# One f32 product in place of three f16 products in an expert's second layer and the layer behind it

## The chip, the cores and the metric

The kernel runs as one program on the 8 cores of one Trainium2 chip, each core on its own tokens; nothing is exchanged between them. The metric is device time in microseconds (us) of the slowest core. Engines: PE is TensorE, whose weight loads are told apart as PEld; DVE is VectorE; ACT is ScalarE; POOL is GpSimd; SP is SyncE.

## What is computed

```python
mod = (silu(c) @ wmod).reshape(4, 6, 1, 128)             # shifts, scales, gates of each batch
h = layernorm(x) * (1 + ca) + sa
x = x + ga * minGRU_block(h)                             # silu layers, Wz and Wh, scan over tokens, Wo
h = layernorm(x) * (1 + cb) + sb
# FFN part, on each core 2 experts with 256 tokens each:
xa  = layernorm(h, g, b) @ attn_w + attn_b + h
up  = gelu(xa @ w1[e] + b1[e])                           # 128 -> 512
y   = up @ w2[e] + b2[e]                                 # 512 -> 128, "second expert layer"
out = gelu(y @ next_w + next_b)                          # "last layer"
x = x + gb * out
```

All arrays are f32. Each core makes 512 output tokens (of up to 1024 that the scan runs over).

## The kernel before

Activations lie transposed: channels on the 128 partitions, tokens along the free side. A hidden layer of 512 channels is four planes (j = 0 to 3). **Three products**: PE multiplies f16 operands. To keep f32 accuracy, a weight w is split into `w_hi` (64 w rounded to f16, by ACT) and `w_lo` (the remainder, by DVE, `split_lo`, L544), and an activation v into `v_hi` and `v_lo`; the product is w_hi v_hi + w_lo v_hi + w_hi v_lo, accumulated in PSUM in f32. The factor 64 is taken out with `scale=UNSCALE` by whatever reads PSUM. A few small products were already f32 on both sides (L1041, L1132, L1146, L1154, L962): the trace has two weight loads and two matmul records for each of these calls. The transposes (L925, L1046, L1066, L1115) are f32 too, with one record each.

**Order of the work.** Each engine has one instruction list written out by hand, and semaphores join them. The front loads and splits the weights and makes the input planes; the middle (40 to 72 us) is a dense row of products for Wz and Wh in four groups of tokens; the tail works on three parts of the 512 tokens, `PARTS`: part 0 with 256 tokens (expert 0), parts 1 and 2 with 128 tokens each (expert 1). For each part p the tail goes:

- `output_block` (Wo), `turn_h2` (transpose), `attention` (three products), `attention_turn` (transpose), and ACT and DVE make `xa_hi` (L451) and `xa_lo` (L691);
- `expand_high` and `expand_low` (L1078, L1079, L1086): 4 planes, three products each, into `up_bank`; ACT's `expanded` (L459) makes `up` with Gelu, in f32;
- `up_hi` is a copy of `up` in f16 made by DVE (`up_high`, L706) for the ten pairs in `HIGH_ON_DVE`, and by ACT, as a second Gelu, for the other two; `up_lo` comes from DVE (L710) or POOL (L330);
- `contract_high` (L1096, two products for each plane) and `contract_low` (L1101, one) fill `down_bank`, 4 planes deep; ACT makes `y_hi` (L465) and then DVE `y_lo` (L691);
- `next_high` (L1120, two products) and `next_low` (L1125, one) fill `next_bank`; ACT's `next_gelu` (L472) makes g; DVE's `residual2` (L728) adds the transposed residual, which `turn_x1` (L1115) put into the same bank, and the result is stored by SP (parts 0 and 1) or by ACT's queue (part 2, L535).

The last instructions of ACT in the list are: xin(1, 1 to 3), y_hi(0), the four Gelus of part 2, next_gelu(0), y_hi(1), y_hi(2), next_gelu(1), next_gelu(2). Part 2 uses the banks of part 0 again, so `turn_x1(2)` waits until `residual2(0)` is done.

Of the kernel before, what the change touches and what calls it, by code (L numbers as in the profile page):

```python
# [47 lines left out]

HIGH_ON_DVE = ((0, 0), (0, 1), (0, 2), (1, 0), (1, 1), (1, 2), (1, 3), (2, 0), (2, 1), (2, 2))
# [28 lines left out]
def build_program():  # L78
# [12 lines left out]
    with ExitStack() as ctx:  # L91
# [26 lines left out]
        w_hi = {n: sb(f"{n}_hi", [P, b, c], F16) for n, (b, c) in WEIGHTS.items()}  # L118
        w_lo = {n: sb(f"{n}_lo", [P, b, c], F16) for n, (b, c) in WEIGHTS.items()}
# [43 lines left out]
        up_hi, up_lo = sb("up_hi", [P, J, N], F16), sb("up_lo", [P, J, N], F16)  # L163
        y_hi, y_lo = sb("y_hi", [P, N], F16), sb("y_lo", [P, N], F16)
# [7 lines left out]
        s_w_hi = {n: sem(f"s_hi_{n}") for n in WEIGHTS}  # L172
        s_w_lo = {n: sem(f"s_lo_{n}") for n in WEIGHTS}
# [31 lines left out]
        s_act_up_hi, s_dve_up_hi = sem("s_act_up_hi"), sem("s_dve_up_hi")  # L205
        s_up_lo = [[sem(f"s_up_lo_{p}_{j}") for j in range(J)] for p in range(len(PARTS))]
        s_dn_psum, s_y_hi, s_y_lo = sem("s_dn_psum"), sem("s_y_hi"), sem("s_y_lo")
# [41 lines left out]

        def up_hi_made(p, j):  # L250

            if (p, j) in HIGH_ON_DVE:
                return s_dve_up_hi, HIGH_ON_DVE.index((p, j)) + 1
            planes = [(q, k) for q in range(len(PARTS)) for k in range(J) if (q, k) not in HIGH_ON_DVE]
            return s_act_up_hi, planes.index((p, j)) + 1

        def up_made(p, j):

            return up_hi_made(p, j) if (p, j) in HIGH_ON_DVE else (s_up[p], j + 1)

# [39 lines left out]
        def _(pool):  # L300
# [26 lines left out]
            def up_low(p, j):  # L327
                at = part_cols(p)
                pool.wait_ge(*up_made(p, j))
                nc.gpsimd.tensor_tensor(up_lo[:, j, at], up[:, j, at], up_hi[:, j, at], ALU.subtract).then_inc(s_up_lo[p][j], 1)  # L330

# [54 lines left out]
            up_low(0, 0)  # L386
            up_low(0, 3)
            up_low(1, 0)
            for j in range(2, 4):
                up_low(1, j)  # L390
            up_low(2, 0)
        @block.scalar
        def _(act):
# [60 lines left out]
            def expanded(p, planes=range(J)):  # L454
                for j in planes:
                    act.wait_ge(s_up_psum, J * p + (j + 1 if p != 1 else 2 * (j // 2 + 1)))
                    at = part_cols(p)
                    for dst, made in ((up, s_up[p]),) if (p, j) in HIGH_ON_DVE else ((up_hi, s_act_up_hi), (up, s_up[p])):
                        nc.scalar.activation(dst[:, j, at], up_bank[p][j], ACT.Gelu, scale=UNSCALE,  # L459
                                             bias=cols[:, C_EB1 + J * expert(p) + j:C_EB1 + J * expert(p) + j + 1]  # L460
                                             ).then_inc(made, 1)

            def expert_high(p):
                act.wait_ge(s_dn_psum, p + 1)
                nc.scalar.activation(y_hi[:, part_cols(p)], down_bank[p][:, 0:width(p)], ACT.Copy, scale=UNSCALE  # L465
                                     ).then_inc(s_y_hi, 1)

            def next_gelu(p):
# [3 lines left out]
                nc.scalar.activation(g[:, part_cols(p)], next_bank[p][:, 0:width(p)], ACT.Gelu, scale=UNSCALE,  # L472
# [15 lines left out]
            for n in ("up0", "dn0", "wn", "up1", "dn1"):  # L488
                split_hi(n)
# [37 lines left out]
            expert_high(0)  # L527
            expanded(2)
            next_gelu(0)
            expert_high(1)  # L530
            expert_high(2)
# [6 lines left out]
        def _(dve):  # L538
# [162 lines left out]
            def expert_low(p):  # L701
                psum_low(down_bank[p], UNSCALE, y_hi, y_lo, s_y_hi, p, s_y_lo)

            def up_high(p, j):
                dve.wait_ge(s_up[p], j + 1)
                nc.vector.tensor_copy(up_hi[:, j, part_cols(p)], up[:, j, part_cols(p)]).then_inc(s_dve_up_hi, 1)  # L706

            def up_low(p, j):
                dve.wait_ge(*up_made(p, j))
                nc.vector.tensor_tensor(up_lo[:, j, part_cols(p)], up[:, j, part_cols(p)], up_hi[:, j, part_cols(p)],  # L710
                                        ALU.subtract).then_inc(s_up_lo[p][j], 1)

# [91 lines left out]
            for n in ("up0", "dn0", "wn", "up1", "dn1", "wa"):  # L804
                split_lo(n)
# [102 lines left out]
        def _(pe):  # L908
# [180 lines left out]
            def contract_high(p, j):  # L1089
                n = f"dn{expert(p)}"  # L1090
                if p < LAST and j == 0:
                    pe.wait_ge(s_up[p], 1 + p)
# [215 lines left out]
```

## Time and profile before

| | |
|---|---|
| time of three runs | 92.64 us median, 92.0 lowest, 94.3 highest |
| span of the profiled execution | 91.0 us (core 2, the slowest; the cores lie between 88.7 and 91.0) |
| median less this span | 1.6 us (the lowest run: 1.0 us) |
| DVE, ACT, POOL busy, of the span | 77%, 50%, 37% |
| HBM read | 5.13 MB, in the first 26 us |

For the profiled execution only the span from the first to the last instruction is known; the times of the runs also hold what lies around it. Engine busy times are sums over overlapping records for pipelined matmuls, so starts of successive matmuls tell more than their durations: a record's duration holds the way through the array too.

### The profile page before, as it was taken

The page shows a single profiled execution, that of the slowest core. Times are in us where ns is not written, and L with a number is a line of the kernel's source. Part 1 is how long each engine was busy: PE and PEld are TensorE (multiplying, and loading weights), DVE is VectorE, ACT ScalarE, POOL GpSimd, SP SyncE. Part 2 cuts the span into 40 slices and gives each one's busy share as a digit, 9 for nine tenths or more (in the row PEclk, how much of TensorE's full clock was granted, in tenths as well). Part 3 has the DMA queues.
Part 4 walks back from the last instruction along what each step waited for, and adds up shares of the span by engine and source line. Part 5 has one row for each costly group of instructions (what it writes and reads, how often), then busy time and mean ns, then how long its engine had stood idle before and what let it go on. Part 6 is the DMA issues. An engine that isn't in the chain of part 4 may idle for free.

```text
span 91.0 us, 2141 instructions; the slowest of 8 cores (88.7 to 91.0 us)
## 1 busy us (share of the span) xinstructions
PE 77.3 (85%) x607; PEld 50.7 (56%) x607; DVE 70.0 (77%) x188; ACT 45.5 (50%) x107; POOL 33.3 (37%) x53
## 2 busy tenths in 40 slices
PE   1956699899993099999999999999999957899960
PEld 0313346444440043444445888899999934688830
DVE  2454966899999999984787802997999999779951
ACT  4204420799999500598000373148247841568940
POOL 4035277158989800000000000053416655755500
PEclk9999555999999975999999999999999999579999
DMA  0689999895000000000000000000000000000011
GB/s 10 133 201 242 229 322 346 230 311 209 25 0 4 0 7 0 0 0 0 0 0 0 0 7 0 0 4 4 7 0 7 0 0 0 4 0 7 4 58 58
DMA packets 3467, 5.52 MB, mean 61 GB/s; under 512 B 512, under 2 KB 1792, under 8 KB 3456
## 3 DMA queue, kind: packets, MB, share of 16 engines
q1 hardware_dynamic: 3312, 5.33, 21.0%
q8 instruction: 5, 0.08, 0.4%
q10 hardware_dynamic: 144, 0.07, 0.2%
q14 instruction: 6, 0.05, 0.2%
HBM read 5.13 MB, written 0.26 MB: 59 GB/s over the span
## 4 chain that ended last, share of the span: by engine, by line
PE 56%; DVE 17%; issue 11%; DMA 7%; ACT 3%; SPq 3%; DVEq 0%; ACTq 0%
PE bank L915 11%; PE bank L911 11%; PE bank L912 11%; DMA wmod_sb<-wmod 7%; DVE xin_hi L594 4%; PE bank L939 3%; PE bank L943 3%; PE bank L1096 2%; DVE wz_lo L544 2%; PE bank L1146 2%; DVE hs L622 2%; PE bank L1078 2%; DVE bb L604 2%; PE bank L1086 1%; PE bank L1101 1%
## 5 line engine op out<-in xcount | busy, mean ns | idle before, releaser
L324 POOL TENSOR_TENSOR s_lo<-wh_raw,s_hi 128x128 f16<-128x128 f32 (+1 forms) x10 | 6.1, 606 | 33.4 <-ACT s_hi L443 33.4
L915 PE MATMUL bank<-xin_lo,wz_hi 128*128 128x128 f16 (+2 forms) x64 | 16.6, 284 | 0.0
L911 PE MATMUL bank<-xin_hi,wz_hi 128*128 128x128 f16 (+2 forms) x64 | 16.6, 284 | 0.0
L912 PE MATMUL bank<-xin_hi,wz_lo 128*128 128x128 f16 (+2 forms) x64 | 16.4, 281 | 0.0
L911 PE MATMUL bank<-xin_hi,wh_hi 128*128 128x128 f16 (+2 forms) x64 | 15.9, 272 | 0.0
L915 PE MATMUL bank<-xin_lo,wh_hi 128*128 128x128 f16 (+2 forms) x64 | 15.9, 272 | 0.0
L912 PE MATMUL bank<-xin_hi,wh_lo 128*128 128x128 f16 (+2 forms) x64 | 15.9, 272 | 0.0
L430 ACT ACTIVATE z<-bank,cols_sb 128x128 f32<-128x128 f32 (+2 forms) x16 | 7.6, 473 | 10.9 <-PE bank L915 10.9
L604 DVE SCALAR_TENSOR_TENSOR bb<-bank,bh,z 128x128 f32<-128x128 f32 (+2 forms) x16 | 7.5, 468 | 7.2 <-PE bank L915 7.2
L311 POOL TENSOR_TENSOR rstd<-var_eps,minus_half 128x2 f32<-128x2 f32 (+1 forms) x10 | 7.1, 715 | 10.2 <-DVE var_eps L563 10.2
L443 ACT ACTIVATE s_hi<-wh_raw 128x128 f16<-128x128 f32 (+1 forms) x12 | 4.0, 345 | 7.9 <-DVE wh_raw L630 7.9
L912 PEld LDWEIGHTS bank<-xin_hi,wz_lo 128*128 128x128 f16 x64 | 6.4, 100 | 2.5 <-issue 0.8
L911 PEld LDWEIGHTS bank<-xin_hi,wz_hi 128*128 128x128 f16 x64 | 6.4, 100 | 2.5 <-issue 0.5
L915 PEld LDWEIGHTS bank<-xin_lo,wz_hi 128*128 128x128 f16 x64 | 6.4, 100 | 2.5 <-issue 0.8
L432 ACT ACTIVATE a<-bank,minus_bz 128x128 f32<-128x128 f32 (+2 forms) x16 | 7.6, 474 | 0.0
L912 PEld LDWEIGHTS bank<-xin_hi,wh_lo 128*128 128x128 f16 x64 | 6.3, 98 | 2.1
L911 PEld LDWEIGHTS bank<-xin_hi,wh_hi 128*128 128x128 f16 x64 | 6.3, 98 | 2.1
L915 PEld LDWEIGHTS bank<-xin_lo,wh_hi 128*128 128x128 f16 x64 | 6.3, 98 | 2.1
L318 POOL TENSOR_TENSOR xin_lo<-xin,xin_hi 128x512 f16<-128x512 f32 x4 | 5.8, 1458 | 3.4 <-DVE xin_hi L594 3.4
L920 PE MATMUL bank<-zeros 128*128 128x512 f16 x10 | 4.2, 575 | 1.9 <-DVE zeros L762 1.9
L544 DVE SCALAR_TENSOR_TENSOR wz_lo<-wz_raw,wz_hi 128x512 f16<-128x512 f32 x4 | 5.5, 1402 | 0.0
L622 DVE TENSOR_TENSOR_SCAN hs<-a,bb 128x512 f32<-128x512 f32 x4 | 4.9, 1225 | 0.7 <-DVE bb L604 0.5
(155 smaller groups left out, 181.9 us busy)
## 6 DMA issues: line engine op xcount, KB each, us to landing
wz_raw<-wz SPq DMA_DIRECT2D x2, 512.0 KB, 8.4
wh_raw<-wh SPq DMA_DIRECT2D x2, 512.0 KB, 11.6
w_raw<-w SPq DMA_DIRECT2D x2, 256.0 KB, 5.5
up_raw<-up SPq DMA_DIRECT2D x2, 256.0 KB, 10.8
dn_raw<-dn SPq DMA_DIRECT2D x2, 256.0 KB, 10.9
x_all<-x SPq DMA_DIRECT2D x2, 128.0 KB, 3.0
x_all<-x SPq DMA_DIRECT2D x1, 256.0 KB, 5.8
wmod_sb<-wmod SPq DMA_DIRECT2D x1, 256.0 KB, 6.0
```

What stands on the lines that cost most here:

```text
L311: nc.gpsimd.tensor_tensor(rstd[n][:, at], var_eps[n][:, at], minus_half[:, 0:len(tiles)], ALU.pow).then_inc(s_rstd[n], 1)
L318: nc.gpsimd.tensor_tensor(xin_lo[:, j, at], xin_plane(half, j), xin_hi[:, j, at], ALU.subtract).then_inc(s_xin_lo, 1)
L324: nc.gpsimd.tensor_tensor(s_lo[:, j, at], s32[:, j, at], s_hi[:, j, at], ALU.subtract).then_inc(s_s_lo[p][j], 1)
L430: nc.scalar.activation(z[:, j, at], gate_bank(grp, j), ACT.Sigmoid, scale=UNSCALE, bias=cols[:, C_BZ + j:C_BZ + j + 1]).then_inc(s_z, 1)
L432: nc.scalar.activation(a[:, j, at], gate_bank(grp, j), ACT.Sigmoid, scale=-UNSCALE, bias=minus_bz[:, j:j + 1]).then_inc(s_a, 1)
L544: nc.vector.scalar_tensor_tensor(out=w_lo[n][:, at], in0=(source or raw[n])[:, at], scalar=WSCALE, in1=w_hi[n][:, at], op0=ALU.mult, op1=A ...
L604: nc.vector.scalar_tensor_tensor(out=bb[:, j, at], in0=hidden_bank(grp, j), scalar=bh64[:, j:j + 1], in1=z[:, j, at], op0=ALU.add, op1=ALU ...
L622: nc.vector.tensor_tensor_scan(hs[:, j, GROUPS[grp]], a[:, j, at], bb[:, j, at], state, ALU.mult, ALU.add).then_inc(s_scan, 1)
L911: nc.tensor.matmul(psum, w_hi[n][:, block, w_cols], v_hi, start=first, stop=False)
L912: nc.tensor.matmul(psum, w_lo[n][:, block, w_cols], v_hi, start=False, stop=False)
L915: return nc.tensor.matmul(psum, w_hi[n][:, block, w_cols], v_lo, start=False, stop=final)
L920: nc.tensor.matmul(psum[:], zeros[:, 0:P], zeros[:], start=True, stop=True)
```

## The change

The weights of the second expert layer (`dn0`, `dn1`) and of the last layer (`wn`) are no longer split. `contract(p, j)` multiplies `raw["dn"]` with `up`, both f32, in one call for each plane, and `next_layer(p)` does so with `raw["wn"]` and `y`. Gone are: ACT's and DVE's splits of these three weights; all of `up_hi` and `up_lo`; `y_hi` and `y_lo`, of which one f32 copy `y` by ACT is left; the scale of `next_gelu`. The instruction lists of the tail are written anew.

```diff
+WHOLE = ("dn0", "dn1", "wn")
...
-            up_low(0, 0)
-            up_low(0, 3)
-            up_low(1, 0)
-            for j in range(2, 4):
-                up_low(1, j)
-            up_low(2, 0)
...
-                    for dst, made in ((up, s_up[p]),) if (p, j) in HIGH_ON_DVE else ((up_hi, s_act_up_hi), (up, s_up[p])):
-                        nc.scalar.activation(dst[:, j, at], up_bank[p][j], ACT.Gelu, scale=UNSCALE,
...
+                    nc.scalar.activation(up[:, j, at], up_bank[p][j], ACT.Gelu, scale=UNSCALE,
...
+            def expert_out(p):
                 act.wait_ge(s_dn_psum, p + 1)
+                nc.scalar.activation(y[:, part_cols(p)], down_bank[p][:, 0:width(p)], ACT.Copy).then_inc(s_y, 1)
...
-            for n in ("up0", "dn0", "wn", "up1", "dn1"):
+            for n in ("up0", "up1"):
                 split_hi(n)
...
-            up_high(0, 0)
             variance3(2)
-            up_high(0, 1)
             turned2_low(2)
-            up_low(0, 1)
             attended_low(1)
             attended(2)
-            up_high(0, 2)
-            up_low(0, 2)
-            up_high(1, 0)
             attended_low(2)
-            for j in range(1, 4):
-                up_high(1, j)
-            up_low(1, 1)
-            expert_low(0)
-            for j in range(3):
-                up_high(2, j)
-            for j in range(1, 4):
-                up_low(2, j)
             residual2(0)
-            expert_low(1)
-            expert_low(2)
...
+            def contract(p, j):
+
+                if j == 0:
+                    pe.wait_ge(s_raw[f"dn{expert(p)}"][0], 16)
+                pe.wait_ge(s_up[p], max(j, p if p < LAST else 0) + 1)
+                mm = nc.tensor.matmul(down_bank[p][:, 0:width(p)], raw[f"dn{expert(p)}"][:, j], up[:, j, part_cols(p)],
+                                      start=j == 0, stop=j == J - 1)
...
+                nc.tensor.matmul(next_bank[p][:, 0:width(p)], raw["wn"][:, 0], y[:, part_cols(p)], start=True, stop=True
                                  ).then_inc(s_next_psum, 1)
...
             for j in range(2, 4):
-                contract_high(0, j)
-            for j in range(J):
-                contract_low(0, j)
+                contract(0, j)
             expand_high(2, 0)
             expand_low(2, 0)
             expand_high(2, 1)
-            contract_high(1, 0)
             expand_low(2, 1)
...
+            for j in range(J):
+                contract(1, j)
+            next_layer(0)
             for j in range(2):
...
+                contract(2, j)
+            turn_x1(1)
             for j in range(2, 4):
...
+                contract(2, j)
+            next_layer(1)
             turn_x1(2)
...
+            next_layer(2)
```

## Rows read from the trace of the kernel before

**Rows 1.** The profile's page: span, engines, and the granted clock in 40 slices.

```profile
span 91.0 us, 2141 instructions; the slowest of 8 cores (88.7 to 91.0 us)
...
PE 77.3 (85%) x607; PEld 50.7 (56%) x607; DVE 70.0 (77%) x188; ACT 45.5 (50%) x107; POOL 33.3 (37%) x53
...
PEclk9999555999999975999999999999999999579999
```

**Rows 2.** Busy time in two stretches (start:end, length, busy us (count), clock, DMA).

```profile
77.60:80.90 3.30, 3.23 (x17) 2.43 (x18) 2.68 (x14) 1.54 (x6) 1.98 (x4) 0.50 0.00 0
84.30:86.20 1.90, 1.90 (x29) 1.63 (x27) 1.90 (x8) 1.89 (x8) 1.33 (x3) 1.00 0.02 4
```

**Rows 3.** PE's instructions in order of time (start, us, engine, line, operands), the tail.

```profile
80.93 0.29 PE L1096 MATMUL bank<-up_hi,dn_hi 128*128 128x256 f16 x1
...
81.55 0.39 PE L1115 MATMUL bank<-ident,x 128*128 128x128 f32 x2
81.78 0.22 PE L1078 MATMUL bank<-xa_hi,up_hi 128*128 128x128 f16 x1
81.84 0.22 PE L1079 MATMUL bank<-xa_hi,up_lo 128*128 128x128 f16 x1
...
82.92 0.27 PE L1096 MATMUL bank<-up_hi,dn_lo 128*128 128x256 f16 x1
83.03 0.82 PE L1101 MATMUL bank<-up_lo,dn_hi 128*128 128x256 f16 x4
...
85.44 0.22 PE L1096 MATMUL bank<-up_hi,dn_lo 128*128 128x128 f16 x1
85.57 0.22 PE L1096 MATMUL bank<-up_hi,dn_hi 128*128 128x128 f16 x1
...
86.34 0.55 PE L1101 MATMUL bank<-up_lo,dn_hi 128*128 128x128 f16 x3
...
87.80 0.22 PE L1125 MATMUL bank<-y_lo,wn_hi 128*128 128x128 f16 x1
```

**Rows 4.** The same view of PE and PEld, around f32 products in other stages.

```profile
10.75 0.85 PE L1146 MATMUL bank<-wmod_sb,silu_wide 128*128 128x384 f32 x1
11.39 0.21 PE L1147 MATMUL bank<-silu_c,wmod_sb 128*128 128x1 f32 x1
...
72.90 0.30 PEld L1041 LDWEIGHTS bank<-xg,ident 128*128 128x128 f32 x2
72.93 0.46 PE L1041 MATMUL bank<-xg,ident 128*128 128x128 f32 x2
73.12 0.10 PEld L1028 LDWEIGHTS bank<-wo_hi,s_hi 128*128 128x128 f16 x1
73.23 0.22 PE L1028 MATMUL bank<-wo_hi,s_hi 128*128 128x128 f16 x1
```

**Rows 5.** The same view of DVE and ACT in the tail.

```profile
82.92 0.88 ACT L459 ACTIVATE xin<-bank,cols_sb 128x128 f32<-128x128 f32 x3
...
85.49 0.92 DVE L710 TENSOR_TENSOR up_lo<-xin,up_hi 128x128 f16<-128x128 f32 x3
...
86.98 0.28 ACT L465 ACTIVATE y_hi<-bank 128x128 f16<-128x128 f32 x1 [0.66 <-PE bank L1101]
87.36 0.29 DVE L691 SCALAR_TENSOR_TENSOR y_lo<-bank,y_hi 128x128 f16<-128x128 f32 x1 [0.36 <-ACT y_hi L465]
88.11 0.37 ACT L472 ACTIVATE g<-bank,next_bias 128x128 f32<-128x128 f32 x1 [0.27 <-PE bank L1125]
```

**Rows 6.** The same view of PE and DVE in the front, with idle time and releaser.

```profile
31.81 0.46 PE L962 MATMUL bank<-wa_raw,mean_weights 128*128 128x128 f32 x2 [3.72 <-DVE wa_raw L797]
...
37.76 0.68 DVE L544 SCALAR_TENSOR_TENSOR dn_lo<-dn_raw,dn_hi 128x512 f16<-128x512 f32 x1
...
41.91 0.75 DVE L604 SCALAR_TENSOR_TENSOR bb<-bank,bh,z 128x512 f32<-128x512 f32 x1 [1.26 <-PE bank L915]
```

**Rows 7.** One core's span and mean granted clock, of the list of cores.

```profile
core 5: 88.7 us, clock 0.980
```

More of the change, by code:

```diff
@@ L162, in build_program @@
         up = xin
-        up_hi, up_lo = sb("up_hi", [P, J, N], F16), sb("up_lo", [P, J, N], F16)
-        y_hi, y_lo = sb("y_hi", [P, N], F16), sb("y_lo", [P, N], F16)
+        y = sb("y", [P, N])
         g, result = sb("g", [P, N]), sb("result", [P, N])
@@ L171, in build_program @@
         s_raw = {n: [sem(f"s_raw_{n}_{k}") for k in range(2 if n in ("wz", "wh") else 1)] for n in WEIGHTS}
-        s_w_hi = {n: sem(f"s_hi_{n}") for n in WEIGHTS}
-        s_w_lo = {n: sem(f"s_lo_{n}") for n in WEIGHTS}
+        s_w_hi = {n: sem(f"s_hi_{n}") for n in WEIGHTS if n not in WHOLE}
+        s_w_lo = {n: sem(f"s_lo_{n}") for n in WEIGHTS if n not in WHOLE}
         s_stored, s_last_stored = sem("s_stored"), sem("s_last_stored")
@@ L204, in build_program @@
         s_up = [sem(f"s_up_{p}") for p in range(len(PARTS))]
-        s_act_up_hi, s_dve_up_hi = sem("s_act_up_hi"), sem("s_dve_up_hi")
-        s_up_lo = [[sem(f"s_up_lo_{p}_{j}") for j in range(J)] for p in range(len(PARTS))]
-        s_dn_psum, s_y_hi, s_y_lo = sem("s_dn_psum"), sem("s_y_hi"), sem("s_y_lo")
+        s_dn_psum, s_y = sem("s_dn_psum"), sem("s_y")
         s_next_psum, s_g, s_out = sem("s_next_psum"), sem("s_g"), sem("s_out")
@@ L471, in next_gelu @@
                     act.wait_ge(s_next_bias, 1)
-                nc.scalar.activation(g[:, part_cols(p)], next_bank[p][:, 0:width(p)], ACT.Gelu, scale=UNSCALE,
+                nc.scalar.activation(g[:, part_cols(p)], next_bank[p][:, 0:width(p)], ACT.Gelu,
                                      bias=next_bias[:, expert(p):expert(p) + 1]).then_inc(s_g, 1)
@@ L1087, in expand_low @@
                                      start=False, stop=final).then_inc(s_up_psum, 1)
[L1089 to L1092, printed above, removed]
-                if j or (p, j) in HIGH_ON_DVE or p == LAST:
-                    pe.wait_ge(*up_hi_made(p, j))
-                for w in (w_hi, w_lo):
-                    nc.tensor.matmul(down_bank[p][:, 0:width(p)], w[n][:, j], up_hi[:, j, part_cols(p)],
-                                     start=j == 0 and w is w_hi, stop=False)
-            def contract_low(p, j):
-                pe.wait_ge(s_up_lo[p][j], 1)
-                mm = nc.tensor.matmul(down_bank[p][:, 0:width(p)], w_hi[f"dn{expert(p)}"][:, j], up_lo[:, j, part_cols(p)],
-                                      start=False, stop=j == J - 1)
+            def contract(p, j):
[4 more added lines that the diff above has]
+                                      start=j == 0, stop=j == J - 1)
                 if j == J - 1:
@@ L1115, in turn_x1, with next_layer @@
                     nc.tensor.transpose(next_bank[p][:, at:at + P], x1[:, i], ident[:])
-            def next_high(p):
-                pe.wait_ge(s_y_hi, p + 1)
-                for w in (w_hi, w_lo):
-                    nc.tensor.matmul(next_bank[p][:, 0:width(p)], w["wn"][:, 0], y_hi[:, part_cols(p)], start=w is w_hi,
-                                     stop=False)
-            def next_low(p):
-                pe.wait_ge(s_y_lo, p + 1)
-                nc.tensor.matmul(next_bank[p][:, 0:width(p)], w_hi["wn"][:, 0], y_lo[:, part_cols(p)], start=False, stop=True
+            def next_layer(p):
+                pe.wait_ge(s_y, p + 1)
+                if p == 1:
+                    pe.wait_ge(s_up[1], J)
+                nc.tensor.matmul(next_bank[p][:, 0:width(p)], raw["wn"][:, 0], y[:, part_cols(p)], start=True, stop=True
                                  ).then_inc(s_next_psum, 1)
             def next_bias_product():
-                pe.wait_ge(s_w_lo["wo"], 1)
+                pe.wait_ge(s_raw["wn"][0], 16)
                 pe.wait_ge(s_b, J)
@@ L1217, in _ @@
             for j in range(2, 4):
-                contract_high(0, j)
-            for j in range(J):
-                contract_low(0, j)
+                contract(0, j)
             expand_high(2, 0)
```

57 lines of the change are left out of this document (8 added, 49 removed).

## The prediction, made before the kernel was run

> **What bounds the kernel now.** I read the page first, then the busy time by stretch, then the order of time of each engine from 72 us on. The page [rows 1] shows PE busy for 85% of a span of 91.0 us and, in the row of the granted clock, 5s near the end. The stretches [rows 2] give that dip its place: on core 2, the slowest, the clock is 0.50 (the 1.2 GHz level) from 77.6 to 80.9 us, and 1.00 (2.4 GHz) behind it. The change's first product stands at 80.93 [rows 3], so nothing of it can move that dip. Core 5, without the dip, ends 2.3 us earlier [rows 7].
>
> Behind it PE is full, but DVE and ACT are too: from 84.3 to 86.2 us, 1.90, 1.90 and 1.89 of 1.90 us [rows 2]. In order of time [rows 3] one sees both at work: where operands are ready, narrow products (128 columns) start 0.056 us apart (81.78 to 81.84) and wide ones (256) 0.11 us apart (82.92 to 83.03). Elsewhere gaps stand between them: 0.13 us from 85.44 to 85.57; the four wide `up_lo` products last 0.82 us, where four at 0.11 and the way through the array are 0.60; the last three `up_lo` products at 86.34 wait for DVE's three L710 (85.49, 0.92 us [rows 5]). So the tail is PE's, stretched by waits for parts.
>
> **The front.** ACT loses three splits and DVE three (twice 0.68 us for dn and a short one for wn, [rows 6]). I cost this at nothing. PE's one long wait, 3.72 us at 31.81, is for `wa_raw` by DVE, ahead of all of these in its list; and DVE, behind its splits, idles 1.26 us before its first L604 at 41.91 because PE isn't there yet. The cover is PE's own row of products; without it the gain would be at most the 1.6 us of DVE's splits. `next_bias_product` waits for less; it stands behind other work at 72.8 us, so nothing.
>
> **What an f32 call costs.** Two loads and two records for each. At 1.2 GHz a record of 384 columns takes 0.64 us to the next start (10.75 to 11.39 [rows 4]), which is two column times for each column. At 2.4 GHz the second record of L1041 (128 columns) starts at 73.12, when the next load may begin, and the next product at 73.23: 0.11 us, again two column times (256 / 2.4 GHz = 0.107). So a narrow call is 0.21 us against 0.167 for three f16 products, and a wide call, which no row shows at full clock, 0.43 us against 0.33. Bounds for the wide call: 0.21 (were it one column time; the rows exclude it nearly) and 0.85 (all at 1.2 GHz). I take 0.43, from the 384-column row halved for the clock.
>
> The two loads of L1041 start at 72.90 and last 0.30 together, so each takes 0.11 us, and the first record streams while the second load goes on. In a row of calls loads and records then run side by side, each at 0.11 us. Alone, the call took 0.30 us from 72.93 to 73.23: 0.085 more than 0.214. I take the hidden value, since the twelve `contract` calls stand in rows of two to four and their f32 weights wait for nothing.
>
> The Trainium skill says, in "TensorE: Matmul & The Clock Gate", section "Weight-path perf modes", that the fast weight load isn't given to FP32 weights. The trace agrees in that f32 loads have records of 0.19 us and f16 ones of 0.10. If that load shows in each call, the sum is that of the first rival below; if it hides, my own.
>
> **The sum for PE, 80.93 to the end of the second expert layer.** Before, the last `contract_low` leaves at 86.78 (0.17 us before its record's end at 86.89), so 5.85 us. Its work: 12 wide products of `contract` and 3 of `next`, 15 x 0.11 = 1.65; 24 narrow, 24 x 0.056 = 1.34; and the rest, which stays: attention(2) 3 x 0.056 = 0.17, the two transposes of turn_x1(0) 0.23 (81.55 to 81.78 [rows 3]), 24 narrow products of `expand` 1.34, attention_turn(2) 0.11, turn_x1(1) 0.11, together 1.96. That is 4.95 us, so 0.90 us are gaps. After: 1.96 + 4 wide calls 1.71 + 8 narrow 1.71 + the wide `next_layer(0)` 0.43 = 5.81 us. **PE pays 0.86 us and gets 0.90 us of gaps back**, if no new wait comes. I looked for one, call by call:
> - contract(0, 0) and (0, 1) delay attention(2) by about 0.4 us, to 81.8; DVE's attended(2) moves from 81.83 to 82.2, xa_hi(2) to 83.1, and xa_lo(2) is ready at 83.75. PE comes to expand_high(2, 0) at 83.8 (83.71 before). Tight, but no wait.
> - ACT makes xin(1, 1 to 3) in 0.26 us each [rows 5], up to 84.1, then y(0) and xin(2, 0 to 3), up to 85.5. PE needs up(1, 3) at 85.1, y(0) at 85.3, up(2, 0) at 85.75. No wait.
> - next_gelu(0) moves from 85.68 to about 86.0, since `next_layer(0)` leaves later. Queued behind it on ACT is y(1), ready at 86.65 and so for PE at 86.76; PE arrives at 86.74. Nothing to speak of.
> - turn_x1(2) waits for residual2(0), which DVE now ends at 87.05; y(2) comes later than that.
> - The twelve DVE and POOL remainders and ten casts that are gone leave DVE with little in this stretch; nothing on the path is theirs but attended_low and attended, which come no sooner, since PE or ACT releases them.
>
> **The last hop.** Before: y_hi(2) at 86.98, then DVE's y_lo at 87.36, then L1125 at 87.80 and the Gelu at 88.11 [rows 3, 5]: 1.13 us from y_hi to Gelu. After: y(2) at about 87.0 (86.74 + 0.17 + 0.09), 0.28 us long, 0.11 to the first f32 load at 87.39, 0.22 for two loads, 0.275 for the second record, 0.09 to ACT: Gelu(2) at 87.97, so 0.10 us less in the hop and 0.04 from PE. What follows (residual, store) is the same. next_gelu(1), ahead of it on ACT, starts at 87.35 and is out of the way.
>
> Net: -0.14 us, span 90.9 us. The median of the runs lies 1.64 us above the profiled span, so the median comes out at **92.5 us**: no change. A core whose dip still lasts when `contract(0, 0)` comes isn't worse off: the dip ends at its time, whatever is multiplied in it.
>
> **Rivals.**
> 1. *PE becomes the bound with its weight loads in the open (slower).* For it: PE has no gap left after the change, each f32 load takes as long as the narrow record that should hide it (0.11 and 0.11), and the only call at full clock that I can time cost 0.30 us. Against: the record that hides it is at least as long, and the two transposes at 81.55, also f32 but with one record each, take 0.11 us apiece, loads included. Price: 12 + 3 calls x 0.085 = 1.28, less 0.14: +1.1 us, 93.7. It decides from 0.01 us exposed per call on, since nothing is slack. Chance 0.20.
> 2. *A second stretch at low clock falls into the f32 row (slower).* The dip of rows 2 has 3.3 us for 1.65 us of work; one more such gives +1.6, 94.2 us, and with some of rival 1 over 2%. Against: PE is fuller behind 80.9 than before. Chance 0.06.
> 3. *f32 records cost less than I take, so that ACT bounds the tail (faster).* With half the columns' time the PE path shrinks by 2.1 us; ACT, as full as PE from 84.3 to 86.2 [rows 2], then allows the Gelu(2) some 1.2 us sooner: 91.3. Rows 4 speak against it. Chance 0.05.
> 4. *The change does not do what it says in the tail, but its lighter front does something:* fewer ACT and DVE splits between 28 and 40 us start the middle earlier, up to 1.6 us: 90.9. Rows 6 speak against it. Chance 0.03.
>
> **Numbers.** My forecast has 0.66. Its own range is 91.9 to 93.1 (0.3 us of waits in one direction, a share of the 0.9 us of gaps in the other, and a spread of 0.6 us between the two lower runs before). To hold 8 in 10 with rival 1: 91.5 to 93.7. 2% is 1.85 us, about what a measurement of this kernel tells from no change: faster by that 0.04 (rivals 3 and 4, with the spread of the runs), slower by that 0.07 (rival 2 with part of rival 1, or loads that are exposed twice per call), within 0.89.
>
> **What the profile of the changed kernel would show.** Right: two records for each of the fifteen calls, 0.107 us apart in the narrow ones and 0.213 in the wide; PE without a gap from 80.9 to 86.7; about 0.66 us between the end of y(2) and Gelu(2) start; DVE half empty from 83 on. Wrong: starts of 0.15 us or more between narrow records (rival 1); clock 0.50 behind 82 us (rival 2); PE waiting for ACT's y or up (rival 3, or a wait I missed); PE's wait at 31.8 shorter (rival 4).

## The result, and the profile after

The changed kernel takes 93.41 us (median of 20 runs, 92.87 to 94.73) against 93.18 us (20 runs, 92.0 to 94.61) of the kernel before on the same chip: a ratio of 1.0073, 95% interval 1.0038 to 1.0108. That is 0.7% slower, or 0.68 us with an interval from 0.35 to 1.01 us. Ratios here and below leave out executions in which the cores of one die show a lower granted clock and take longer, and so the ratio is more than the two medians over all runs, 0.23 us apart, would give. The forecast was no change, 92.5 us, 0.14 us less than before. The time lies outside the forecast's own range (91.9 to 93.1) and inside the wider one that makes room for rival 1 (91.5 to 93.7); the sign is wrong.

The page of the changed kernel, with span, engines and granted clock as in [rows 1]:

```profile
span 92.0 us, 2034 instructions; the slowest of 8 cores (89.3 to 92.0 us)
...
PE 78.7 (86%) x592; PEld 52.4 (57%) x592; DVE 63.3 (69%) x166; ACT 43.7 (47%) x102; POOL 30.6 (33%) x47
...
PEclk9999999999999859999999999999999995559999
```

DVE has 6.7 us less to do and ACT 1.8, PE 1.4 us more. Whole spans are poor witnesses for 0.7 us, since the eight cores of one execution come to the tail up to 2.1 us apart (their bias products stand at 70.63 to 72.78 us in the changed kernel). Three stretches repeat much better and carry the rest of this text: from the bias product (`next_bias_product`, the last thing that PE does before the work on the columns starts) to the first product with dn; from there to the end of the last dn record; and from there to the start of the last Gelu.

The tail on PE, on core 5, which keeps its clock at 1.00 there, in order of time (start, us, engine, line, operands; to be held against [rows 3]):

```profile
71.49 0.28 PE L1066 MATMUL bank<-cols_sb,wn_raw 128*128 128x2 f32 x2
...
78.89 1.10 PE L1039 MATMUL bank<-xin,dn_raw 128*128 128x256 f32 x4
79.82 0.22 PE L1001 MATMUL bank<-wa_hi,h2T_hi 128*128 128x128 f16 x1
...
81.02 1.08 PE L1039 MATMUL bank<-xin,dn_raw 128*128 128x256 f32 x4
81.94 0.22 PE L1023 MATMUL bank<-xa_hi,up_hi 128*128 128x128 f16 x1
...
82.61 1.11 PE L1039 MATMUL bank<-xin,dn_raw 128*128 128x128 f32 x8
83.55 0.60 PE L1059 MATMUL bank<-y,wn_raw 128*128 128x256 f32 x2
83.99 0.61 PE L1039 MATMUL bank<-xin,dn_raw 128*128 128x128 f32 x4
84.43 0.27 PE L1053 MATMUL bank<-ident,x 128*128 128x128 f32 x1
84.54 0.61 PE L1039 MATMUL bank<-xin,dn_raw 128*128 128x128 f32 x4
85.47 0.46 PE L1059 MATMUL bank<-y,wn_raw 128*128 128x128 f32 x2 [0.32 <-ACT y L439]
```

The reader sees two records for each call, as forecast, and PE with hardly a gap from 78.89 to the last dn record. The two waits that the sum did not hold are ahead of 78.89 and at 85.47.

The same three stretches on the kernel before's core 5, which has no low clock either: 6.99, 6.02 and 1.23 us. After: 7.40, 6.26 and 1.32 us. So the change costs 0.41 + 0.24 + 0.09 = 0.74 us on this core, and more than half of it stands ahead of the first product that the change touches. That this is near the 0.68 us of the runs is chance: most cores, the slowest among them, have a stretch of low clock there and lose less, as follows.

**Ahead of the first dn product.** DVE on core 5 of the kernel before, in order of time, idle time and its cause in brackets:

```profile
76.03 0.14 DVE L563 TENSOR_SCALAR var_eps<-mean_var 128x1 f32<-128x1 f32 x1
76.09 0.34 DVE L660 SCALAR_TENSOR_TENSOR u<-bank,mean_var,mod_rows 128x128 f32<-128x128 f32 x1
...
77.75 0.35 DVE L684 SCALAR_TENSOR_TENSOR xa<-bank,rstd,h_biased 128x128 f32<-128x128 f32 x1
```

The same of the changed kernel:

```profile
76.02 0.14 DVE L536 TENSOR_SCALAR var_eps<-mean_var 128x1 f32<-128x1 f32 x1
76.31 0.35 DVE L633 SCALAR_TENSOR_TENSOR u<-bank,mean_var,mod_rows 128x128 f32<-128x128 f32 x1 [0.16 <-issue]
...
78.15 0.35 DVE L657 SCALAR_TENSOR_TENSOR xa<-bank,rstd,h_biased 128x128 f32<-128x128 f32 x1 [0.18 <-POOL rstd L296]
```

Up to 76.02 the two agree to 0.02 us. Then `centred2(2)` starts 0.22 us late. The bracket says "issue": DVE waits for nothing that the profile shows. Everything behind it is late by that, and `attended(1)` by 0.40 us, so `contract(0, 0)` as well. DVE's code here is the same in both kernels; what differs is that three weight splits are gone from its list 36 us earlier.

On cores whose clock falls here, the late start costs nothing. The six cores of the kernel before with 3.4 us of low clock take 7.84 to 8.18 us from the bias product to the first dn product, the four such cores of the changed kernel 7.93 to 8.12; with 6.8 us of low clock it is 8.32 and 8.35 to 8.36. DVE is as late there (`centred2(2)` starts 0.30 us behind `var_eps` on core 2), but from the first product of `expand_high(0, 0)` on PE has no gap to lose at 1.2 GHz. Busy time of the engines and PEclk, core 2, from that product to the first dn product, before and then after:

```profile
77.67:80.93 3.26, 3.26 (x17) 2.40 (x18) 2.64 (x13) 1.50 (x6) 1.94 (x5) 0.50 0.00 0
77.31:80.47 3.16, 3.15 (x17) 2.32 (x18) 2.29 (x11) 1.42 (x6) 1.99 (x4) 0.52 0.01 3
```

So on core 2, the slowest one before, the change costs only what the tail behind the first dn product loses: 5.95 to 6.19 us and 1.22 to 1.32, 0.34 us in all.

**In the last hop.** The chain of waits of the changed kernel, core 5 (start, us, what):

```profile
83.72 0.45 PE bank L1059 x2
84.16 0.02 issue
84.19 0.02 ACTq L442
84.20 0.32 issue
84.52 0.02 ACTq L444
84.54 0.04 issue
84.58 0.04 ACT g L445
84.62 0.33 issue
84.95 0.28 ACT y L439
85.23 0.24 issue
85.47 0.47 PE bank L1059 x2
```

`ACTq L442` is `next_gelu(0)`'s wait for PE, met at 84.19; the next instruction of the list, a wait that has long been met, comes 0.32 us later. So the Gelu starts 0.42 us behind the f32 record that releases it, y(1) stands behind it, and `next_layer(1)` on PE waits for y(1).

### The profile page after: what moved, and what is told of

Its sections match the earlier page's. It is cut to its first block, busy times and chain, and to the rows that moved or that the text cites. A ratio compares the mean times of both kernels' runs of the same rounds, so it can differ in the third digit from the quotient of the medians.

```text
span 92.0 us, 2034 instructions; the slowest of 8 cores (89.3 to 92.0 us)
## 1 busy us (share of the span) xinstructions
PE 78.7 (86%) x592; PEld 52.4 (57%) x592; DVE 63.3 (69%) x166; ACT 43.7 (47%) x102; POOL 30.6 (33%) x47
## 4 chain that ended last, share of the span: by engine, by line
PE 63%; DVE 14%; DMA 7%; issue 6%; ACT 4%; SPq 3%; DVEq 0%; ACTq 0%
PE bank L856 13%; PE bank L857 13%; PE bank L860 13%; DMA wmod_sb<-wmod 7%; PE bank L1039 4%; DVE xin_hi L567 4%; DVE wz_lo L517 3%; PE bank L884 3%; PE bank L888 2%; ACT hs L388 2%; PE bank L1080 2%; PE bank L1023 2%; PE bank L1031 1%; PE bank L1024 1%; SPq L261 1%
## 5 line engine op out<-in xcount | busy, mean ns | idle before, releaser
L433 ACT ACTIVATE xin<-bank,cols_sb 128x128 f32<-128x128 f32 (+1 forms) x12 | 4.2, 403 | 3.5 <-PE bank L1031 3.5
```

What stands on the lines that cost most here:

```text
L433: nc.scalar.activation(up[:, j, at], up_bank[p][j], ACT.Gelu, scale=UNSCALE, bias=cols[:, C_EB1 + J * expert(p) + j:C_EB1 + J * expert(p) ...
```

## The experiments

Theory 1, after the result: the f32 calls cost PE more than the gaps give back, because the first weight load of each row of calls shows. Theory 2: the rest is no arithmetic at all, but instructions that arrive late at certain places of an engine's list, and the change has moved those places. Rivals: waits of the new dataflow (y(1) behind the Gelu, PE's order, the raw weights' wait), and the low clock.

### One half of the change at a time

`next_only` is the kernel before with the last layer alone in f32:

```diff
-            next_high(1)
+            next_layer(1)
...
-            next_low(1)
-            next_high(2)
-            next_low(2)
+            next_layer(2)
```

> Only the last layer (next_layer) goes to f32; the second expert layer keeps its three f16 products. Measure: the clean tail, from the first product of the second expert layer to the start of the last Gelu, on cores whose clock is 1.00 all through it (7.16 to 7.25 us before, 7.50 to 7.59 after the change). My theory (the loss comes from the first f32 weight load of each row of calls, from a Gelu of part 0 that starts 0.3 us late because more f32 calls stand behind next_layer(0), and from what queues behind it): here f16 products stand behind next_layer(0), so the Gelu of part 0 starts 0.1 us after its record's end, and the tail is 7.1 us, 0.1 shorter than before. Rival (f32 columns on PE are the whole loss, and the last layer has its share of it): the tail is 7.3 us or longer. Time: theory 0.999 of before, rival 1.002.

`contract_only` is the changed kernel with the last layer back in three f16 products:

```diff
-WHOLE = ("dn0", "dn1", "wn")
+WHOLE = ("dn0", "dn1")
...
-            next_layer(2)
+            next_low(1)
+            next_high(2)
+            next_low(2)
```

> Only the second expert layer goes to f32; the last layer keeps y_hi, y_lo and three f16 products. My theory: the three exposed first loads (0.2 us) stay, the hop y_hi, y_lo, product is as long as before (1.22 us from the end of the last dn record to the last Gelu); whether the Gelu of part 0 is late tells the two causes of its lateness apart: if it is late because f32 calls stand behind, in PE's list, a product whose end it waits for, it is late here too (0.4 us behind its record's end), though its own product is f16; if the f32 form of its own product is the cause, it starts 0.15 us behind it as before. Tail 7.45 us in the second case, 7.6 in the first. Rival (PE columns alone): 7.4. Time: 1.005 of before.

Measured: `next_only` 1.0001 (0.9957 to 1.0046), from the first dn product to the last Gelu 7.02 us on its core without low clock, 0.23 less than before's 7.25. `contract_only` 0.9985 (0.9941 to 1.003), 7.38 us, 0.13 more. Their sum would be a gain of 0.10; together they lose 0.33 (7.58). Two things can explain the difference. Each half alone draws on the same gaps of PE, which can be filled only once; that is argued, not shown. And neither half alone has the late instruction of the last hop; with the wn split still in ACT's list, the chain of waits of `contract_only` reads at that place:

```profile
85.39 0.02 issue
85.41 0.02 ACTq L442
85.42 0.04 issue
85.46 0.02 ACTq L444
```

0.04 us, where the changed kernel has 0.32. `next_only` came out as expected. `contract_only` did not: its tail is 0.07 us under the 7.45 expected, nearer to the rival's 7.4, and 1.005 in time lies outside the interval; that rival (PE's columns alone) is not refuted by this run. But why is `next_only` not faster by its 0.23 us? Its bias product stands 7.19 us ahead of the first dn product, 0.20 more than before, and `contract_only`'s 7.22. Both have an "issue" gap on DVE too, each at another instruction. DVE of `contract_only`, core 5:

```profile
77.20 0.15 DVE L536 TENSOR_SCALAR var_eps<-mean_var 128x1 f32<-128x1 f32 x1 [0.16 <-issue]
```

and of the kernel `next_fill` below, whose DVE list is that of `next_only`:

```profile
76.17 0.29 DVE L552 BATCH_NORM_STATS2 stats<-h 128x6 f32<-128x128 f32 x1 [0.21 <-issue]
```

With none, one and two of the three splits left ahead in the list, the gap sits at `centred2(2)`, at the `var_eps` one instruction ahead, and at the `stats` ahead of that. Counted in the traces, with the waits as entries of their own, the late one is the same entry each time: the 316th of DVE's list, on all eight cores. It is `centred2(2)` itself in the changed kernel, the wait ahead of `var_eps` in `contract_only`, and the wait ahead of `stats` in `next_only` and `next_fill`. In the kernel before it is a wait that comes while DVE is busy with 0.34 us of work, so that its lateness costs nothing.

### The waits of the last hop

`turn_early` puts the second transpose of the residual right behind `next_layer(0)`, to see whether what PE does behind it delays the Gelu:

```diff
             next_layer(0)
-            for j in range(2):
-                contract(2, j)
             turn_x1(1)
-            for j in range(2, 4):
+            for j in range(J):
                 contract(2, j)
```

> The changed kernel with turn_x1(1) directly behind next_layer(0) in PE's list, ahead of contract(2, 0) and (2, 1). In the changed kernel the Gelu of part 0 starts 0.43 us behind the end of its product's record and 0.15 us behind the start of turn_x1(1) on all cores looked at. If its release hangs on the f32 calls between the two, it starts about 0.1 us behind its record's end here and the clean tail is 7.3 us. If it has nothing to do with what stands behind the product, it is 0.43 us late again and the tail stays 7.5 to 7.6 us.

One run, 94.42 us; the hop is 1.33 us as in the changed kernel, and the wait of 0.33 us stands at the same `ACTq` line. PE's order is not the cause. (One run says nothing of the time.)

`y1_first` sets y(1) ahead of the Gelu on ACT and drops the second wait of `next_layer(1)`:

```diff
-            next_gelu(0)
             expert_out(1)
+            next_gelu(0)
...
-                if p == 1:
-                    pe.wait_ge(s_up[1], J)
```

> The changed kernel with y(1) ahead of the Gelu of part 0 in ACT's list, and next_layer(1) waiting for y alone (turn_x1(1) ahead of it has already waited for up). My theory: y(1) starts 0.9 us sooner, next_layer(1) follows the last contract call without a wait, but turn_x1(2) still waits for residual2(0), which hangs on the late Gelu of part 0; tail 7.5 us, 0.05 to 0.1 shorter than with the change alone. Rival (ACT's order is the whole of the last hop's loss): tail 7.3 us. Rival (PE's columns are all): no difference, 7.55 us. Time: 1.006 of before, against 1.0073 with the change alone.

Measured 0.9995 (0.995 to 1.0041). The hop falls from 1.32 to 1.06 to 1.08 us. But the gap is not gone: the 0.32 us now stand ahead of y(1), which is what holds that place of ACT's list now, and do less harm there. The tail is 7.27 to 7.29 us: the expected 7.5 and 1.006 are missed, and the number of the rival that puts the whole loss of the hop on ACT's order (7.3) is met. The place of the gap says why: the order matters because it decides what stands at the late entry, the 188th of ACT's list in both kernels. ACT, core 5:

```profile
82.46 1.14 ACT L433 ACTIVATE xin<-bank,cols_sb 128x128 f32<-128x128 f32 x4
84.07 0.28 ACT L439 ACTIVATE y<-bank 128x128 f32<-128x128 f32 x1 [0.47 <-PE bank L1039]
84.29 0.47 ACT L445 ACTIVATE g<-bank,next_bias 128x256 f32<-128x256 f32 x1
```

### One instruction more on ScalarE, 55 us earlier

`pad_act` adds an instruction of 128x1 elements that nothing waits for; `after_again` is the changed kernel itself, beside it on the same chip.

```diff
             for n in ("up0", "up1"):
                 split_hi(n)
+            nc.scalar.activation(pad_out[:], minus_half[:, 0:1], ACT.Copy)
```

> The changed kernel with one more ACT instruction (128x1, into a tile of its own) at 30 us, where ACT idles for 6 us. In the changed kernel and in y1_first alike, 0.32 us pass on ACT between the semaphore wait that stands behind xin(2, 3) in its list and whatever instruction comes next (a second wait in one, the copy y(1) in the other); elsewhere it is 0.04 to 0.05 us. Theory A: the gap hangs on the place in ACT's instruction list (the instruction behind that wait isn't there yet when the wait ends). Then one more instruction ahead moves the gap off the wait, the Gelu of part 0 starts 0.15 us behind its record's end instead of 0.43, the last hop is 1.05 to 1.1 us and the clean tail 7.25 to 7.3. Theory B: the gap comes from a wait for an f32 product, or from a wait that blocks long; then nothing changes: 0.43, 1.32 and 7.5 us. Time: A 1.004 of before, B 1.007.

> The changed kernel once more, beside the next three on one chip: 1.005 to 1.010 of before; its clean tail 7.50 to 7.59 us, of which 6.19 to 6.27 to the end of the last dn record and 1.32 from there to the last Gelu, as in its first profile.

In `after_again` the hop is 1.33 us, in `pad_act` 1.06 to 1.08 us on all eight cores. ACT of `pad_act`, core 5:

```profile
85.97 0.47 ACT L446 ACTIVATE g<-bank,next_bias 128x256 f32<-128x256 f32 x1 [0.69 <-PE bank L1061]
86.34 0.27 ACT L440 ACTIVATE y<-bank 128x128 f32<-128x128 f32 x1
86.91 0.28 ACT L440 ACTIVATE y<-bank 128x128 f32<-128x128 f32 x1 [0.30 <-PE bank L1041]
```

The piece of PE in its chain of waits, `next_layer(0)`, ends at 85.81, so the Gelu starts 0.16 us behind it, where it was 0.42 (84.16 to 84.58) in the changed kernel. One idle instruction shifts the list by one place: the 188th entry is now `next_gelu(0)`'s wait for PE, which would stand idle anyway, and 0.26 us of the tail go. The time as a whole does not resolve it: 0.999 (0.9938 to 1.0042) for `pad_act`, 0.9966 (0.991 to 1.0022) for `after_again`. That second interval does not meet the 1.0038 to 1.0108 of the first comparison. So the ratio of whole runs moves by about 1% from chip to chip, for the same two kernels (the mean span of a core on this chip is 90.54 us for the changed kernel and 90.51 for the kernel before), while the three stretches repeat within 0.1 us at full clock. What follows is judged by the stretches first.

### No low clock

In both kernels PE stands idle for about half of 73.5 to 76.2 us, and on most cores the clock then falls to 0.50. (Core 5 of the kernel before idles as much, busy for 1.59 us of 73.0 to 75.7, and keeps its clock; what else decides isn't shown.) Nineteen products of zeros with 256 columns, into a bank that is free there, fill the idle time:

```diff
+            def filler(count):
+                for _ in range(count):
+                    nc.tensor.matmul(bank[0][:, SLOT:N], zeros[:, 0:P], zeros[:, 0:SLOT], start=True, stop=True)
...
+            filler(3)
             attention_turn(0)
+            filler(3)
             turn_h2(1)
+            filler(3)
             expand_high(0, 0)
```

> The kernel before with 19 f16 products of zeros (256 columns, into the free half of a PSUM bank), 3 to 5 of them ahead of each of the five waits in which PE idles from 73.5 to 77.6 us. On 7 of 8 cores of the kernel before, the clock falls to 0.50 for 3.4 or 6.8 us between 74.4 and 81.4. If PE's idling brings that fall, it is gone here on most cores, and the span of the slowest core is 1.0 to 1.7 us shorter: 0.985 of before. If the fall has another cause, nothing changes, or 1.002 for the filler's own time.

> The changed kernel with the same 19 products. If the fall of the clock goes, what is left between this and before_fill is the clean tail: 0.34 us, 0.4%. Theory (the change costs 0.34 us in a clean tail and 0.5 us more where the low clock reaches into it): the ratio of this to before is that of before_fill plus 0.004. Rival (the cost of the change comes mostly from the low clock): this is as fast as before_fill.

Busy time of the engines, PEclk, DMA share and GB/s in two stretches, core 2 of the kernel before:

```profile
73.50:76.20 2.70, 1.36 (x17) 0.91 (x15) 2.70 (x14) 0.67 (x3) 1.76 (x3) 1.00 0.00 0
76.20:82.30 6.10, 5.49 (x38) 4.14 (x39) 4.89 (x24) 3.35 (x10) 3.18 (x7) 0.72 0.00 1
```

and of `before_fill`:

```profile
73.50:76.20 2.70, 2.48 (x27) 1.70 (x26) 2.70 (x15) 0.51 (x2) 1.34 (x3) 1.00 0.00 0
76.20:82.30 6.10, 6.06 (x59) 4.44 (x60) 5.87 (x27) 4.69 (x15) 4.14 (x8) 1.00 0.01 4
```

PE is busy for 2.48 us in place of 1.36, and the clock stays at 1.00. So it does through the tail on all sixteen cores of the two kernels. `before_fill` takes 0.9852 (0.9773 to 0.9931), `after_fill` 0.9908 (0.9853 to 0.9963). The loss of the change is still there, and now on every core alike: 7.38 to 7.40, 6.26 to 6.27 and 1.31 to 1.33 us against 6.97 to 7.01, 5.94 to 6.00 and 1.22 to 1.23. That is 0.40 + 0.30 + 0.10 = 0.80 us; the mean span of a core says 90.24 against 89.43, 0.81 +- 0.35 us (95%). The low clock isn't what makes the change slower: it hides the first of the three losses.

It does add to it where it lasts. On two cores of the changed kernel it reaches into the f32 calls:

```profile
80.70:82.40 1.70, 1.70 (x5) 1.15 (x5) 0.29 (x1) 0.95 (x3) 0.01 (x1) 0.50 0.00 0
```

(core 4, busy time in a stretch as above). There the tail from the first dn product takes 8.43 us, against 7.90 on the core of the kernel before whose low clock lasts as long: 0.53 us more, where cores at full clock have 0.33.

### The missing instructions on VectorE

`fill_pad_dve` is `after_fill` with three instructions of 128x1 elements in the place of the three splits:

```diff
             split_lo("wo", wo_gated)
+            for k in range(3):
+                dve.wait_ge(s_bias, 2)
+                nc.vector.tensor_copy(pad_dve[:, k:k + 1], cols[:, C_G:C_G + 1])
```

> The changed kernel with the 19 zero products in TensorE's waits, and with three small DVE instructions (128x1 copies, each behind a wait that has long been met) where the change took out three weight splits, at about 40 us. Theory A, the 0.41 us that the changed kernel loses from its bias product to its first product with dn (7.39 against 6.99 in the filled kernels) hangs on the place of an instruction in DVE's list: with the three back, it is 7.0 to 7.05, the gap in front of centred2(2) on DVE is under 0.05, and the time is 0.4 us under that of the changed kernel with filler, a ratio of about 0.987. Rival B, it is what the f32 product waits for or a transfer: 7.38 to 7.40 as before, ratio 0.991. Rival C, half of each (the gap on DVE goes, 0.2 us is left by the product's two waits): 7.2, ratio 0.989. By all three the stretch from the first dn product to the last Gelu stays at 7.58.

From the bias product to the first dn product it takes 6.94 to 6.97 us on all eight cores, in place of 7.38 to 7.40. DVE, core 5, at the place of the gap:

```profile
76.31 0.14 DVE L537 TENSOR_SCALAR var_eps<-mean_var 128x1 f32<-128x1 f32 x1
76.36 0.34 DVE L634 SCALAR_TENSOR_TENSOR u<-bank,mean_var,mod_rows 128x128 f32<-128x128 f32 x1
```

Start to start 0.05 us where it was 0.29. Theory 2 holds and takes the whole 0.43 us (with the three instructions and their waits back, the 316th entry is again a wait that falls into busy time): rival B (the product's waits, 7.39) and rival C (half of each, 7.2) fall. The rest of the tail stays (7.58 to 7.64). The ratio, 0.9817 (0.9765 to 0.9868), is a little lower than the 0.987 expected; it was taken on another chip than `after_fill`'s 0.9908.

`fill_pad_both` has `pad_act`'s instruction as well.

> As the one before, with one small ScalarE instruction at about 30 us as well. Theory A (both losses hang on places in the lists, and what the change itself costs is the exposed first loads of f32 weights): bias product to first dn product 7.0, first dn product to last Gelu 7.25 to 7.33 against 7.17 to 7.23 of the kernel before with filler, so the time is 0.05 to 0.15 us above that kernel's, ratio 0.985 to 0.988. Rival (the two changes disturb other places of the lists): one of the two numbers stays at 7.4 or 7.58, ratio 0.989 to 0.991.

Measured 6.94 to 6.97 us (7.17 on one core), then 6.26 to 6.27, then 1.07 to 1.08. So both losses by place are gone at once and what remains against `before_fill` is 6.96 + 6.26 + 1.07 = 14.29 to 6.99 + 5.97 + 1.22 = 14.18: 0.11 us. The ratio is 0.9842 (0.9776 to 0.9907), against 0.9852 of `before_fill`: with its lists put right the f32 change costs 0.11 us by the stretches, and the ratios, from two chips, see no difference.

`next_fill` is `next_only` with the filler.

> The last layer alone with f32 operands, the second expert layer with three f16 products, and the 19 zero products. If the tail keeps what the last layer alone gained (6.92 to 7.09, against 7.17 to 7.23) and its 0.20 more ahead of the first dn product (7.19) hangs on the place in DVE's list: no low clock, tail 6.95 to 7.05, sum of both stretches 14.2 as in the kernel before with filler (6.99 plus 7.2), ratio 0.985. If the 0.20 does not show with the filler: ratio 0.983. If the gain of the last layer came only with the low clock ahead: tail 7.2, ratio 0.987.

Measured 7.20, 5.94 to 5.96 and 1.06 to 1.07 us on all eight cores, together 14.22; ratio 0.9852 (0.9785 to 0.9919). As expected, its gain in the tail goes into the gap on DVE. All four kernels with the filler and no more than one exposed gap (`before_fill`, `fill_pad_dve`, `fill_pad_both`, `next_fill`) come out 1.5 to 1.8% under the kernel before, and can't be told from each other.

### Where the exposed load is paid

`scatter` sets the four f32 calls of `contract(1, j)` between the f16 products of `expand(2)`, in place of one row behind them.

```diff
             expand_high(2, 0)
+            contract(1, 0)
             expand_low(2, 0)
+            contract(1, 1)
             expand_high(2, 1)
+            contract(1, 2)
             expand_low(2, 1)
-            for j in range(J):
-                contract(1, j)
+            contract(1, 3)
```

> The changed kernel with the four f32 products contract(1, j) set between the four f16 pairs of expand(2), in place of one row behind them. Theory A, each f32 product that follows f16 ones shows its weight load for 0.06 to 0.08 us: four such places in place of one, so from the first dn product to the end of the last dn record 6.19 to 6.27 of the changed kernel plus 0.65 (the four expand products' 0.86 counted inside now, less the row's 0.21 that was there anyway and stands either way) - in sums of records, the eight f32 records of contract(1) plus the eight f16 products of expand(2) take 0.18 to 0.24 us more than in the changed kernel when one adds the gaps between them. Rival, the 0.07 is paid once whenever the operand type changes to f32 and back, or is no matter of weight loads but of the waits on ScalarE: the gaps between these sixteen records add up as before, within 0.05.

PE in `scatter`, core 5, clock 1.00:

```profile
83.92 0.22 PE L1024 MATMUL bank<-xa_hi,up_lo 128*128 128x128 f16 x1
83.98 0.44 PE L1039 MATMUL bank<-xin,dn_raw 128*128 128x128 f32 x2
84.26 0.28 PE L1031 MATMUL bank<-xa_lo,up_hi 128*128 128x128 f16 x2
84.37 0.44 PE L1039 MATMUL bank<-xin,dn_raw 128*128 128x128 f32 x2
84.65 0.22 PE L1023 MATMUL bank<-xa_hi,up_hi 128*128 128x128 f16 x1
```

Each call takes 0.28 us from its first record to the next product (83.98 to 84.26, 84.37 to 84.65), where two calls in a row take 0.44. The single records show at which end it is paid: in `scatter` a call's records start at 83.981 and 84.146, the f16 product behind it at 84.257, so 0.165 us from the first record to the second and 0.111 from the second to what follows. In the changed kernel's row of eight narrow records the starts are 82.606, 82.771, 82.882, 82.994 and so on to 83.441 and 83.552: once 0.165, then 0.111 or 0.112 each. The price is the step to the second record of the first call behind f16 products, 0.054 us. Leaving the row costs nothing. It isn't the change of operand type: in the changed kernel `next_layer(1)` stands behind f32 calls and a wait, and its second record comes 0.184 us behind its first (`next_layer(2)`: 0.173). In the row's first call the second load starts 0.110 us after the first, at 82.661, and the second record 0.110 us after that load, so it is its own load that it waits for. The block, from the first product of `expand(2)` to `next_layer(0)`, takes 83.76 to 85.53, 1.77 us, against 81.94 to 83.55, 1.61 us, in the changed kernel. That is 0.16 us for three more entries, 0.054 each; 0.18 to 0.24 was expected, so the size was a little too high, and the rival (within 0.05 in all) falls. The other number expected, 0.65 us more for the whole stretch, was a wrong count, since the products of `expand(2)` stood in that stretch before as well: it is 6.35 to 6.43 us in place of 6.19 to 6.27.

## Why the prediction was wrong, step by step

- **The place of the low clock, and PE as what bounds the tail:** right. PE has hardly a gap from the first dn product to the last one.
- **The front costs nothing by its work:** right in its own terms. DVE's idle time ahead of its first product of the scan grows on most cores, from 1.26 us [rows 6] to 2.62. PE's wait for `wa_raw` differs between cores (3.72 to 4.28 us before, 3.71 to 4.28 after; 3.87 on core 5 in both), not between kernels, and from that product's first record to the bias product it is 40.9 to 41.0 us on most cores of both. The rows of the changed kernel, core 4, PE and then DVE:

```profile
31.44 0.77 PE L907 MATMUL bank<-wa_raw,mean_weights 128*128 128x128 f32 x2 [3.87 <-DVE wa_raw L758]
...
41.50 0.75 DVE L577 SCALAR_TENSOR_TENSOR bb<-bank,bh,z 128x512 f32<-128x512 f32 x1 [2.62 <-PE bank L860]
```

- **The removed splits cost nothing later either:** wrong on a core at full clock, and the largest miss there. It is the 0.41 us ahead of the first dn product, nowhere in the sum, and `fill_pad_dve` gives all of it back by three tiny instructions. The sum looked at what the splits hid behind, not at what their leaving would move. On core 2, whose row of products the sum follows, and on the other cores with low clock, it costs nothing. There the steps that failed are the hidden loads and the last hop, below: 0.34 us more in place of 0.14 less.
- **The price of an f32 call:** 0.43 wide and 0.21 narrow was the forecast; inside a row the changed kernel shows 0.44 (83.55 to 83.99), and 0.44 for two narrow ones (83.99 to 84.43). Right but for 0.004 us a narrow record, 0.111 in place of 0.107, which sixteen of them make 0.07.
- **The loads are hidden:** half right, and a mis-sized term. Inside a row they are, but each row's first call shows its own: 0.93, 0.92 and 0.94 us (78.89 to 79.82, 81.02 to 81.94, 82.61 to 83.55) for four times 0.213 = 0.855. Of that the step to the row's second record is 0.074, 0.056 and 0.054 us too long, 0.18 us in all. Rival 1 had such a price, 0.085, but for all fifteen calls; it is paid three times ahead of the last hop, and twice in it (0.073 and 0.062), where the forecast had counted its loads in the open.
- **PE pays 0.86 us and gets 0.90 back:** the row of the last dn products is done 6.09 us behind the first (78.89 to 84.98, which is 84.54 and two calls of 0.22), against a forecast of 5.81. The f32 rows take 0.93 + 0.92 + 0.94 + 3 x 0.44 = 4.11 us against 3.85 in the sum, the f16 products between them 1.98 against 1.96. So the gaps did go, as forecast, and the miss of 0.28 us is the three entries (0.18) and the slightly longer records (0.08), with 0.02 for the rest. The sum also took the before side 0.06 us too high: the last `contract_low` of the row at 86.34 leaves at 86.72, not 86.78.
- **y(1) behind the Gelu is nothing to speak of:** wrong as it came out, though not by its own terms; the last hop was to be 0.10 us shorter and is 0.09 to 0.10 longer. The Gelu came 0.42 us behind its record's end and took y(1) with it. Without the late instruction the forecast holds: in `pad_act` y(1) causes no wait, and the hop is 1.07 us, 0.15 less than before, where 0.10 was forecast. With it, it is 1.32.
- **A core that is still at low clock isn't worse off:** wrong. It loses 0.53 us where the others lose 0.33. Before, part of the low stretch fell on PE's gaps and cost nothing; after, it falls on a row without any.
- **Rivals 2 to 4:** no second stretch of low clock within the f32 rows, no cheaper records, and no gain from the lighter front. The chance of 0.20 for "slower by loads in the open" had the right mechanism at 0.18 us in place of 1.28; instructions that come late by their place in a list were on no list of rivals.

What is shown, and what isn't: that the two gaps go with the place in the instruction list is shown by `y1_first`, `pad_act`, `fill_pad_dve` and by where DVE's gap sits with none, one and two splits ahead of it. The traces point at how the engines get their instructions: the late entries, the 188th on ACT and the 316th on DVE, are 128 apart, and behind each of them, on nearly all cores of these runs, a packet of 8192 bytes starts 0.6 to 1.0 us later in the DMA queue q14, of the kind `instruction`. That is a regular coincidence, not a cause shown: no run changed the size of the entries or the transfers. Nor is it settled why the same two kernels compare at 1.0073 on one chip and at 0.9966 on another.

## What to carry to other kernels

Before costing an f32 call at two records, count how many rows of calls there are, not how many calls: here the first of each row paid 0.054 to 0.074 us for its load, the others nothing. When an engine on the critical path shows "issue" idle of 0.2 to 0.3 us in front of an instruction whose operands are ready, add or take one idle instruction far ahead in that engine's list and look again; count the entries, waits included, for here the late ones kept their numbers (188 and 316) whatever stood there. An edit that removes instructions moves such gaps onto other operations, also in code that it doesn't touch. Look at cores at both clocks, since a loss that shows at full clock can be hidden where PE is the slower one. And compare stretches between two fixed instructions on cores at the same clock, since whole runs of these two kernels compared at 1.0073 and at 0.9966.

## What the runs showed of the hardware that was not expected

- **Late instructions by place:** 0.32 us on ACT and 0.22 us on DVE, where the usual step is 0.04 and 0.05. On ACT one 128x1 instruction 55 us earlier moved it into a wait on all eight cores, where it costs nothing.
- **f32 loads:** an f32 load's record is 0.19 us and an f16 one's 0.10 [rows 4]. In a row they hide beside records 0.111 us apart; behind f16 products the second record of the first call comes 0.165 us after the first, and 0.27 to 0.29 where 0.216 is the step between wide ones. The Trainium skill, in "TensorE: Matmul & The Clock Gate", section "Weight-path perf modes", says that FP32 weights don't get the fast weight load; this trace agrees (0.19 us against 0.10). What it cost in time was 0.054 to 0.074 us at each entry into a row.
- **Idle PE and the clock:** 19 zero products in waits that bounded nothing kept the granted clock at 1.00 through the tail on all sixteen cores of two kernels, and took 1.5% off the kernel before. That is more than the change under study moved.
